# Two layers of scan, attention and experts: the second layer's experts as two groups of gathered blocks

### What does this kernel compute?

```python
# layer 0, experts (all tokens kept)
h = silu(xf @ We1[e] + be1[e]) @ We2[e] + be2[e]
out = out + sum(tg * (ti == e), -1)[:, None] * h
...
# layer 1: h1 = hidden + attention over the heads' own rows; x = layernorm(h1) * ln2_w + ln2_b
logits = x @ router_weight
top_p, top_i = top_k(softmax(logits), 2); top_p = top_p / sum(top_p)
order = argsort(top_i.reshape(-1), stable=True)
cap = ceil(N * K / E * 1.25)                    # 640
valid = within < cap                            # place of a token within its expert
padded_tokens = zeros((E * cap, H)).at[dst].set(x[order // K], mode='drop')
fc2 = gelu(xt @ moe_w1) @ moe_w2                # xt: (E, cap, H)
moe_out = zeros((N, H)).at[padded_tid].add(fc2 * padded_probs[:, None])
return h1 + moe_out
```

### What was edited?

Layer 1's experts now take the form of layer 0's: groups 2 and 3 of 23 blocks each (chunks 0 and 1, chunks 2 and 3) with slot tables made on chip (e_oh, e_tab, e_tac, blk), tokens gathered from a stored copy (xd_st1), and each block's expert weights loaded by an expert number held in a register. The scatters, the zeroed padding, the resident weights M1 and M2 and the folding of the norm's scale into M1 are gone; scale and bias of the norm are applied as a block's transposed tokens leave PSUM. The weight ring has five places for both layers. Gathers g1 of a chunk wait for the stores of its own group alone. The count of the first group (CNT0) is added to the ranks of chunks 2 and 3 for the capacity test.

```diff
-        RE = sb("RE", [P, 4096])
-        WSLOT = [cut(RE, 1024 * n, 1024) for n in range(3)]
-        A0 = [cut(RE, 3072 + 512 * p, 512).rearrange("p (j n) -> p j n", j=NJ0) for p in range(2)]
-        A1 = [cut(RE, 1024 * p, 768).rearrange("p (j n) -> p j n", j=NJ1) for p in range(2)]
-        ZT = cut(RE, 0, NE * CAP // 4)
+        RE = sb("RE", [P, 1024 * NW + 1024])
+        WSLOT = [cut(RE, 1024 * n, 1024) for n in range(NW)]
+        A0 = [cut(RE, 1024 * NW + 512 * p, 512).rearrange("p (j n) -> p j n", j=NJ0) for p in range(2)]
...
-        XD0 = [dram(f"tokens_{g}", [TG, D]) for g in range(NG)]
-        YS0 = [dram(f"outs_0_{g}", [NB * BLK, D]) for g in range(NG)]
-        XS1 = dram("slots_1", [NE * CAP + 2 * T, D])
-        YS1 = dram("outs_1", [NE * CAP + P, D])
+        XD = [dram(f"tokens_{q}", [TG, D]) for q in range(NQ)]
+        YS = [dram(f"outs_{q}", [NB * BLK, D]) for q in range(NQ)]
...
+        for q in range(NQ):
+            layer, g = divmod(q, NG)
+            rk, tac, xd = (("b_rk", "b_tac", "xd_st"), ("e_rk", "e_tac", "xd_st1"))[layer]
+            task("blk", q, (rk, 2 * g + 1))
+            task("b_sel", q, ("blk", q), (tac, 2 * g + 1))
+            task("blk_ix", q, ("b_sel", q))
+            task("blk_rest", q, ("blk", q), ("mod_xc", 0), (rk, 2 * g + 1))
...
-        for e in range(NE):
-            task("x_ld", e, ("e_sc", NT - 1), ("n_tp", 2 * (e - 3) + 1) if e >= 3 else None)
-        for u in range(NU1):
-            e = u // 2
-            task("n_tp", u, ("x_ld", e), ("n_xt", u - 2) if u >= 2 else ("m_y", NG * NB - 1))
-            task("n_xt", u, ("n_tp", u), ("n_hid", u - 2) if u >= 2 else None)
-            task("n_hid", u, ("n_xt", u), ("n_act", NJ1 * (u - 1) - 1) if u >= 2 else ("fold", 0))
-            for j in range(NJ1):
-                task("n_act", NJ1 * u + j, ("n_hid", u), ("n_out", u - 2) if u >= 2 else None)
-            task("n_out", u, ("n_act", NJ1 * u + NJ1 - 1), ("n_y", u - 2) if u >= 2 else None)
-            task("n_y", u, ("n_out", u), ("y_st1", e - 3) if e >= 3 else None)
-        for u in range(NU1 - 1):
-            for j in range(NJ1):
-                needs["n_act", NJ1 * u + j].append(("n_xt", u + 1))
-            needs["n_out", u].append(("n_hid", u + 1))
-        for e in range(NE):
-            task("y_st1", e, ("n_y", 2 * e + 1))
...
-            for t in tiles(c):
-                task("g1", t, ("e_w", NC - 1), ("y_st1", NE - 1), ("f_o", c - 2) if c >= 2 else None)
+            q = NG + c // 2
+            for n, t in enumerate(tiles(c)):
+                task("g1", t, *([("y_st", b) for b in blocks_of(q)] + [("blk_rest", q)] if n == 0 else []),
+                     ("f_o", c - 2) if c >= 2 else ("c_x", NC - 1))
...
-                load(M1[:, :, :], A["L1_ffn_moe_w1"].rearrange("e p n -> p e n"), m_in)
-                load(M2[:, :, :, :].rearrange("p e j n -> p (e j) n"),
-                     A["L1_ffn_moe_w2"].rearrange("e (j p) n -> p (e j) n", p=P), m_in)
-                sp.wait_ge(zeroed, 1)
-                for n in range(4):
-                    load(XS1[0:NE * CAP, :].rearrange("(q p r) d -> q p (r d)", q=4, p=P)[n], ZT, z_in)
-                load(YS1[NE * CAP:, :], ZT[:, 0:D], z_in)
...
+            def xd_st1(c):
+
+                q = NG + c // 2
+                sp.wait_ge(e_n2.of[c], e_n2.nth)
+                load(XD[q][(c % 2) * CH:(c % 2 + 1) * CH, :].rearrange("(t p) d -> p t d", p=P), NX[:, tsl(c), :], xd_in[q])
 
             def w_ld(n):
 
-                g, b = divmod(n, NB)
-                if n == 0:
-                    sp.wait_ge(z_in, 16 * 5)
+                q, b = divmod(n, NB)
                 if b == 0:
-                    sp.wait_ge(blk_w, g + 1)
-                if n >= 3:
-                    sp.wait_ge(m_out, m_outs(n - 3) + 1)
-                e = sp.value_load(EBI[0:1, g, b:b + 1], min_val=0, max_val=NE - 1)
-                load(WSLOT[n % 3][:, 0:HID], A["L0_ffn_We1"][bass.ds(e, 1), :, :].rearrange("a p n -> p (a n)"), w_in[n % 3])
-                load(WSLOT[n % 3][:, HID:].rearrange("p (j n) -> p j n", j=NJ0),
-                     A["L0_ffn_We2"][bass.ds(e, 1), :, :].rearrange("a (j p) n -> p (a j) n", p=P), w_in[n % 3])
+                    sp.wait_ge(blk_w, q + 1)
+                if n >= NW:
+                    sp.wait_ge(m_out, m_outs(n - NW) + 1)
+                w1, w2, hid = ((A["L0_ffn_We1"], A["L0_ffn_We2"], HID), (A["L1_ffn_moe_w1"], A["L1_ffn_moe_w2"], HID1))[layer_of(n)]
+                e = sp.value_load(EBI[0:1, q, b:b + 1], min_val=0, max_val=NE - 1)
+                load(WSLOT[n % NW][:, 0:hid], w1[bass.ds(e, 1), :, :].rearrange("a p n -> p (a n)"), w_in[n % NW])
+                load(WSLOT[n % NW][:, hid:2 * hid].rearrange("p (j n) -> p j n", n=D),
+                     w2[bass.ds(e, 1), :, :].rearrange("a (j p) n -> p (a j) n", p=P), w_in[n % NW])
 
             def y_st(n):
 
-                g, b = divmod(n, NB)
+                q, b = divmod(n, NB)
                 sp.wait_ge(m_y, m_outs(n) + 1)
-                load(YS0[g][b * BLK:(b + 1) * BLK, :], Y0[n % 3], y_in[n % 3])
-
-            def x_ld(e):
-
-                if e == 0:
-                    sp.wait_ge(xs1_in, 16 * 2 * NT)
-                if e >= 3:
-                    sp.wait_ge(m_tp, units(2 * (e - 3) + 2))
-                load(XB1[e % 3], XS1[e * CAP:(e + 1) * CAP, :].rearrange("(p i) d -> p (i d)", p=P), xb1_in[e % 3])
-
-            def y_st1(e):
-
-                sp.wait_ge(m_y, outs(2 * e + 2))
-                load(YS1[e * CAP:(e + 1) * CAP, :].rearrange("(p i) d -> p (i d)", p=P), Y1[e % 3], y_in[e % 3])
-
-            run("SP", xd_st=xd_st, w_ld=w_ld, y_st=y_st, x_ld=x_ld, y_st1=y_st1)
+                load(YS[q][b * BLK:(b + 1) * BLK, :], Y0[n % 3], y_in[n % 3])
...
-            def scatter(dst, index, src, sem):
-                nc.gpsimd.indirect_dma_start(out=dst, out_offset=bass.IndirectOffsetOnAxis(ap=index, axis=0),
-                                             in_=src, in_offset=None).then_inc(sem, 16)
-
             def block_input(n):
 
-                g, b = divmod(n, NB)
+                q, b = divmod(n, NB)
                 if b == 0:
-                    pool.wait_ge(blk_x, g + 1)
-                    pool.wait_ge(xd_in[g], 16 * 2)
+                    pool.wait_ge(blk_x, q + 1)
+                    pool.wait_ge(xd_in[q], 16 * 2)
                 if n >= 3:
                     pool.wait_ge(m_tp, n - 2)
-                gather(XB0[n % 3], XD0[g], XIX[:, g, b:b + 1], xb_in[n % 3])
-
-            def back0(t):
+                gather(XB0[n % 3], XD[q], XIX[:, q, b:b + 1], xb_in[n % 3])
+
+            def back(layer, t):
 
                 c, n = divmod(t, TPC)
-                g = c // 2
+                q = NG * layer + c // 2
                 if t % (2 * TPC) == 0:
-                    pool.wait_ge(blk_y, g + 1)
+                    pool.wait_ge(blk_y, q + 1)
                     for s in range(3):
-                        pool.wait_ge(y_in[s], 16 * in_slot(NB * (g + 1), s))
-                if n == 0 and c >= 2:
-                    pool.wait_ge(c_x, c - 1)
+                        pool.wait_ge(y_in[s], 16 * in_slot(NB * (q + 1), s))
+                if n == 0 and (layer or c >= 2):
+                    if layer and c >= 2:
+                        pool.wait_ge(f_o, c - 1)
+                    else:
+                        pool.wait_ge(c_x, NC if layer else c - 1)
                 for k in range(2):
-                    gather(YG[c % 2][:, k, n, :], YS0[g], YIX[0][:, t, k:k + 1], yg_in[c])
-
-            def to_slots1(t):
-
-                c = t // TPC
-                if t == 0:
-                    pool.wait_ge(z_in, 16 * 5)
-                if t % TPC == 0:
-                    pool.wait_ge(e_n2.of[c], e_n2.nth)
-                    pool.wait_ge(e_rk, c + 1)
-                for k in range(2):
-                    scatter(XS1, SLI[:, t, k:k + 1], NX[:, t, :], xs1_in)
-
-            def back1(t):
-
-                c, n = divmod(t, TPC)
-                if t == 0:
-                    pool.wait_ge(e_w, NC)
-                    for s in range(3):
-                        pool.wait_ge(y_in[s], y1_stored(in_slot(NE, s), s))
-                if n == 0 and c < 2:
-                    pool.wait_ge(c_x, NC)
-                if n == 0 and c >= 2:
-                    pool.wait_ge(f_o, c - 1)
-                for k in range(2):
-                    gather(YG[c % 2][:, k, n, :], YS1, YIX[1][:, t, k:k + 1], yg_in[c])
+                    gather(YG[c % 2][:, k, n, :], YS[q], YIX[layer][:, t, k:k + 1], yg_in[c])
...
+                if layer_of(n):
+                    nc.scalar.activation(XT0[n % 2], PS[:, 2, 0:BLK], ACT.Identity, scale=COL[:, L2W:L2W + 1],
+                                         bias=COL[:, L2B:L2B + 1]).then_inc(m_xt, 1)
+                else:
+                    nc.scalar.activation(XT0[n % 2], PS[:, 2, 0:BLK], ACT.Copy).then_inc(m_xt, 1)
...
+            def st_m_act1(n):
+
```

(137 more changed lines are left out.)

173 lines of the change are left out of this document (53 added, 120 removed).

### What does the profiler show before the change?

How to read it: one execution, slowest core, us unless ns; L and a number is a source line. 1 busy time by engine, 2 the same in 40 slices (tenths; PEclk the granted TensorE clock), 3 DMA queues, 4 the chain that set the end, 5 groups by cost and what they waited for, 6 DMA issues and landing times.

```text
span 561.1 us, 6675 instructions
## 1 busy us (share of the span) xinstructions
PE 365.1 (65%) x1950; PEld 280.2 (50%) x1950; DVE 263.7 (47%) x1063; ACT 183.5 (33%) x473; POOL 227.6 (41%) x230
## 2 busy tenths in 40 slices
PE   3479999898898879947688844425455607992000
PEld 3234658665567876747666734313244605882000
DVE  6994662850166840235535448684656510121122
ACT  1033251138844432434555421114221004550010
POOL 3022400063263221785525268877332670003773
PEclk9999885899999988998889995555865557997555
DMA  5590000315557564165656511101000014411222
GB/s 128 135 335 3 20 19 1 89 45 157 148 160 198 148 173 145 48 194 148 156 143 154 163 39 38 37 11 38 1 0 0 22 54 121 138 71 67 72 72 62
DMA packets 59656, 52.64 MB, mean 94 GB/s; under 512 B 9111, under 2 KB 47876, under 8 KB 59620
## 3 DMA queue, kind: packets, MB, share of 16 engines
q1 hardware_dynamic: 55076, 42.89, 26.0%
q0 software_dynamic: 4544, 9.32, 6.6%
HBM read 39.67 MB, written 12.52 MB: 93 GB/s over the span
## 4 chain that ended last, share of the span: by engine, by line
PE 49%; DVE 18%; POOL 11%; issue 9%; DMA 6%; ACT 4%; SPq 1%; POOLq 0%; ACTq 0%; DVEq 0%
PE PS L1038 44%; POOL YG L767 6%; PE PS L1043 4%; DMA RE<-in_L_ffn_We_dram 3%; POOL slots L771 3%; DVE ST L1391 2%; ACT RE L929 1%; DVE XN L1410 1%; SPq L589 1%; PE PS L1257 1%; DVE YG L1754 1%; DVE YG L1752 1%; DVE MV L1394 1%; DMA outs<-RF 1%; POOL RS L714 1%
## 5 line engine op out<-in xcount | busy, mean ns | idle before, releaser
L767 POOL DMA_INDIRECT RF<-tokens,XIX x46 | 46.8, 1018 | 131.1 <-PE PS L1229 69.4
L767 POOL DMA_INDIRECT YG<-outs,YIX x64 | 62.3, 973 | 74.0 <-DMA outs<-RF 55.8
L929 ACT ACTIVATE RE<-PS,B1B 128x128 f32<-128x128 f32 x184 | 52.6, 369 | 71.8 <-PE PS L1038 71.7
L1038 PE MATMUL PS<-RF,RE 128*128 128x128 f32 x368 | 54.0, 293 | 31.6 <-issue 21.1
L714 POOL TENSOR_TENSOR RS<-VE,MH 128x4 f32<-128x4 f32 x32 | 33.7, 1053 | 83.5 <-DVE VE L1402 73.1
L1038 PEld LDWEIGHTS PS<-RF,RE 128*128 128x128 f32 x368 | 47.9, 202 | 39.4 <-issue 33.2
L1038 PE MATMUL PS<-RE 128*128 128x128 f32 x368 | 52.3, 288 | 1.9 <-DVE RF L1738 1.9
L1038 PEld LDWEIGHTS PS<-RE 128*128 128x128 f32 x368 | 48.9, 204 | 9.2 <-issue 6.8
L1738 DVE COPY RF<-PS 128x128 f32<-128x128 f32 x46 | 13.3, 290 | 73.7 <-PE PS L1038 73.7
L771 POOL DMA_INDIRECT slots<-HB,SLI x32 | 32.0, 1001 | 10.7 <-issue 8.7
L1745 DVE COPY RF<-PS 128x384 f32<-128x384 f32 (+1 forms) x16 | 7.9, 491 | 49.8 <-PE PS L1038 49.8
(11 more groups left out here) (279 smaller groups left out, 753.5 us busy)
## 6 DMA issues: line engine op xcount, KB each, us to landing
RE<-in_L_ffn_We_dram SPq DMA_DIRECT2D x92, 256.0 KB, 3.2
outs<-RF SPq DMA_DIRECT2D x46, 64.0 KB, 3.3
slots<-RE SPq DMA_DIRECT2D x4, 640.0 KB, 6.5
RF<-slots SPq DMA_DIRECT2D x8, 320.0 KB, 3.0
outs<-RF SPq DMA_DIRECT2D x8, 320.0 KB, 2.2
X<-in_L_attn_x3d_dram SPq DMA_DIRECT2D x4, 256.0 KB, 3.2
M<-in_L_ffn_moe_w_dram SPq DMA_DIRECT2D x1, 1024.0 KB, 8.8
tokens<-HT SPq DMA_DIRECT2D x4, 256.0 KB, 3.0
```

The source lines that it names most:

```text
L767: nc.gpsimd.indirect_dma_start(out=dst, out_offset=None, in_=src, in_offset=bass.IndirectOffsetOnAxis(ap=index, axis=0)).then_inc(sem, 16)
L929: last = nc.scalar.activation(A0[n % 2][:, j, :], PS[:, i % 2, j * BLK:(j + 1) * BLK], ACT.Silu, bias=B1B[:, g, b, j:j + 1])
L1038: return nc.tensor.matmul(PS[0:rows, bank, cols], lhsT, rhs, start=start, stop=stop)
```

### How fast was the old version?

| | us |
|---|---|
| kernel, median of 3 (lowest to highest) | 560.42 (559.86 to 566.55) |
| profiled execution, its own time | 562.87 |
| span in the profile of it | 561.1 |
| PE busy | 365.1 (65%) |
| DVE busy | 263.7 (47%) |
| POOL busy | 227.6 (41%) |
| ACT busy | 183.5 (33%) |

### What did the forecast say?

Serial work behind the last chunk's ranks and a 19 us first-layer weight wait were taken as the bounds. From 442 us: 455 first gather, 501 blocks, 504 store, 533 end; less 9 and 2, plus 4: 526 us, range 508 to 545.

### What happened to the run time?

Faster: a run takes 3.5% less time than it did.

The changed kernel takes 538.25 us (median of 4, 535.02 to 542.21) against 560.14 us before (median of 4): a ratio of 0.9648, 95% interval 0.9558 to 0.9739. That is 22 us less, where 34 were forecast. The profiled execution took 537.1 us, its span is 535.4 us.

The account below looks back on a forecast made before the run.

Parts of the forecast that it names:

- 28 us off the closing work: Second layer, behind the last chunk's ranks at 442 us: regrouped, the work ends at 533 us, 91 us instead of 119.
- 9 by the ring: First layer's blocks: five weight places instead of three save perhaps half of the 19 us wait for weights, 9 us.
- 2 by a task that fell away: Folding the norm into resident weights is no longer done, which saves some 2 us.
- put 4 back: Mixing second-layer blocks into the chain of chunks 2 and 3 costs perhaps 4 us.
- 23 blocks at 2.0 us: Second layer's last group: each block moves 384 KB and takes 2.0 us, so 46 us, from 455 to 501.
- the first group's 16 result gathers beside them for nothing: Second layer: the first group's 16 gathers fall beside the last blocks, leaving 16 instead of 32 behind them.
- Tables and first gather, 13 us: Second layer, from the ranks at 442 us: 10 us for the table and 3 for the gather, to 455.
- 16 closing gathers and 9 us: Behind the last store at 504 us: 16 gathers at 1.28 us, 20 us, then 9 of closing work, to 533.
- The strongest way to the other side: Second layer: 46 blocks take 3 us apiece, the first group delays chunks 2 and 3; kernel at 565 us.

### Why was the prediction right about the direction and wrong about the cause?

The main cause of the measured 22 us is the weight ring, not the regrouping of the second layer. The kernel before with a ring of four and nothing else changed took 534.7 us (ratio to before 0.957), as good as the full change (0.965); the full change with the ring of three put back took 581.1 us (1.038). With a ring of four on both sides the regrouped kernel took 552.3 us and the other 534.7.

That the time, 538.25 us against 526 forecast, lay in the range is luck in good part, as errors of opposite sign met. The forecast took 28 us off the closing work, 9 by the ring, 2 by a task that fell away, and put 4 back. The profiled spans (561.1 and 535.4 us) split into 32 us won up to the first layer's last returns, 7 lost from there to the top-two result of the last chunk of tokens (chunk 3), and 1 won behind it.

- *The closing work behind the last ranks shrinks from 119 to 91 us by regrouping.* This is the step that failed. From chunk 3's top-two result to the end it is 115.7 us before and 114.6 after, where the forecast has 88 (533 us less 445.4, before the ring's gain is taken off). About 12 us of that error are the starting event: the forecast started at the scatter at 442.2 us of before, which was chunk 2's. Chunk 3's top-two result came at 445.4 and its slots at 450.4, and in the changed kernel its one-hots come 9 us behind its top-two result (420.8 and 429.7 us). The rest, some 15 us, is in the blocks.
- *23 blocks at 2.0 us, and the first group's 16 result gathers beside them for nothing.* The pace was about right, the nothing was wrong. From the first block gather to the first closing gather the forecast has 52 us; it was 68.2 (437.77 to 505.96 us). GpSimd issues both kinds of gather, one each 1.25 us. With those 16 gathers left out, the stretch was 54.7 us, block gathers came 1.9 us apart, and the kernel took 527.0 us.
- *The ring of five saves half of a 19 us weight wait, 9 us.* Mis-sized. The step took the 9.4% that the chain of waits gave to the load alone, and TensorE's waits for it stood mostly under "issue" (21.1 us, beside 5.1 for the load, between 100 and 330 us). With five places instead of three in the changed kernel the first layer's last returns begin 25.5 us earlier (294.9 against 320.4 us), and the second layer's groups gain 19 more.
- *The norm's scale is no longer folded into resident weights, 2 us.* With the ring of three on both sides the returns begin at 326.9 us before and 320.4 after, with four at 305.3 and 299.7. So about 6 us came from the rest of the change; which part of it, no run shows.
- *Tables and first gather, 13 us.* Right in size: from chunk 3's one-hots at 429.7 us to its first gather's landing, 437.77 and 3.9 us, it is 12 us.
- *Mixing blocks into the chain of chunks 2 and 3 costs 4 us.* Too little. From the returns to chunk 3's top two it takes 118.5 us before and 125.8 after, and at a ring of four 112.4 against 132.1. Holding the blocks back until chunk 3's one-hots gave 116.2.
- *16 closing gathers and 9 us.* Right: 505.96 to 535.4 us is 29.4 us, forecast 29.

The strongest way to the other side that was named, blocks at 3 us apiece and a delayed chain, is nearest to what the changed kernel with the ring of three did. Its chain was 18 us longer than before's (136.4 and 118.5 us) and its last group's block gathers came 2.6 us apart, and it took 581.1 us where 565 were named. That the ring stood between the two cases was not seen.

The Trainium skill, page "DMA: Bandwidth & Descriptors", section on the anatomy of one DMA, says that a transfer by the GpSimd path costs about 2 us whatever its size, most of it for the receipt of the write, plus the bytes at 436 GB/s. An estimate by that page for 256 KB would be 2.6 us; the weight loads here go by SyncE's queue, and the profile has 3.2 us for them at a ring of three and 3.6 at five. The trace agrees that small loads are dear (in the changed kernel those of 16 KB take 2.2 us and more). It differs on the bytes: a load of 128 KB takes 2.4 us there and one of 256 KB 3.6, 1.2 us more where the page's rate would have 0.3.

What stays open is how much of the loss between the returns and chunk 3's top two is TensorE's order, DVE's tables or the clock; holding the blocks back changes all orders at once and doesn't part them. It is open, too, whether SyncE's queue bounds the blocks once GpSimd doesn't. The kernel before with a ring of five was not tried.

### What carries over to other kernels?

When a chain of waits shows a load with a few per cent, look at what the consumer waited for, "issue" included. Here the chain gave the load 19 us, TensorE's waits for the load and for "issue" came to 26, and the ring gave 21.6 (four places) and, in the changed kernel, 25.5 (five). Adding up all that stands beside the load in the chain, 46 us, would have been too much. A change that comes with a deeper ring should be judged with the ring alone beside it; a deeper ring may be all of its gain. Before giving work to an engine "for nothing" beside a critical stream, count what that engine issues for the stream: two gathers put between each pair of block gathers made their spacing 3.75 us, where 1.9 us was the mean without them.

### What did the runs show of the hardware?

The granted clock can differ between two runs over a stretch in which TensorE gets the same instructions in the same order. From 75 us to the first block gather the changed kernel and the one in which the second layer's first 16 result gathers come behind its last block gather have the same order on TensorE. Their windows read (length, busy us and instructions of PE, PEld, DVE, ACT and POOL, granted clock, DMA share, GB/s), first the changed kernel:

```profile
75.00:110.00 35.00, 31.11 (x164) 21.27 (x164) 21.08 (x87) 6.86 (x12) 0.23 (x1) 0.92 0.25 72
75.00:80.00 5.00, 5.00 (x8) 2.15 (x8) 4.41 (x30) 1.37 (x2) 0.00 (x0) 0.50 0.00 0
85.00:90.00 5.00, 5.00 (x33) 4.16 (x34) 1.70 (x9) 0.23 (x1) 0.00 (x0) 1.00 0.02 3
```

Then the other:

```profile
75.00:116.00 41.00, 37.08 (x159) 27.59 (x158) 20.49 (x86) 6.86 (x12) 0.11 (x1) 0.72 0.22 65
75.00:80.00 5.00, 4.98 (x18) 1.96 (x16) 4.76 (x30) 2.28 (x4) 0.00 (x0) 1.00 0.00 0
85.00:90.00 5.00, 5.00 (x20) 4.10 (x19) 0.00 (x0) 0.00 (x0) 0.00 (x0) 0.50 0.00 0
```

By the profile TensorE was busy without a gap from 75 to 90 us in both. In the one the clock rose meanwhile from 0.50 to 1.00, in the other it fell from 1.00 to 0.50. At 0.92 the first gather went out at 109.8 us, at 0.72 at 115.9. Eight matmuls on the shared expert's weights took 1.16 us in the one and 2.07 in the other, which are the two levels of 2.4 and 1.2 GHz. This alone moves a run by 6 us, a quarter of what the change brought, so one profile against another can mislead by that much. Medians of several runs and parts counted from a common event are less exposed to it. The Trainium skill, page "TensorE: Matmul & The Clock Gate", part 1, says that the throttled state is the default and that activity releases it. The trace agrees over the last group's blocks: where their gathers came 1.8 us apart the clock was 0.89, where they came 2.5 us apart it was 0.59. It differs where the clock fell under work without a gap, and it does not show why equal work drew 0.72 in one run and 0.92 in the other.
